# Reordered row moves, a reordered division and single-bank exponentials in the attention stage of a fused two-layer kernel

**Profiler page.** One profiled execution on the slowest core, in us unless ns is written; L12 is line 12 of the kernel. 1 busy time (PEld: TensorE's weight loads), 2 busy tenths in 40 slices (PEclk: granted clock), 3 DMA queues, 4 the chain that ended last, 5 costly groups with the idle time before them and its releaser, 6 DMA issues. The chain is left out here.

```text
span 2113.7 us, 51643 instructions
## 1 busy us (share of the span) xinstructions
PE 2002.6 (95%) x17928; PEld 1761.5 (83%) x17928; DVE 1386.9 (66%) x2818; ACT 1146.5 (54%) x2123; POOL 961.1 (45%) x1062
## 2 busy tenths in 40 slices
PE   7999978999999999979979999999899999999997
PEld 7999976667666676659979999999888888888886
DVE  7888956777777877875646776788654444444452
ACT  6777755666666676655543333344354445454442
POOL 0000012355655665556644444444255656565653
PEclk9999987999999999979989999999999999999998
DMA  8767721233333433239964444544244454445442
GB/s 292 265 261 267 262 70 45 78 113 98 118 123 104 124 121 104 86 100 301 305 219 145 149 152 142 176 148 151 99 93 114 95 112 97 111 95 112 95 84 30
DMA packets 148258, 298.65 MB, mean 141 GB/s; under 512 B 27377, under 2 KB 78322, under 8 KB 141810
## 3 DMA queue, kind: packets, MB, share of 16 engines
q1 hardware_dynamic: 98034, 186.18, 26.6%
q0 software_dynamic: 50048, 110.14, 20.2%
HBM read 187.17 MB, written 95.42 MB: 134 GB/s over the span
## 5 line engine op out<-in xcount | busy, mean ns | idle before, releaser
L1081 POOL TENSOR_SCALAR_AFFINE_SELECT weights_diag<-weights_diag 128x512 f32<-128x512 f32 x256 | 155.4, 634 | 227.9 <-ACT weights_diag L1179 227.8
L1292 DVE TENSOR_REDUCE neg_max<-ring 128x4 f32<-128x1024 f32 (+1 forms) x192 | 232.6, 1214 | 32.5 <-PE ring L1778 32.0
L3096 DVE TENSOR_TENSOR ex_hid<-ex_up_ps,gelu 128x512 f32<-128x512 f32 x128 | 86.9, 688 | 173.0 <-ACT gelu L3006 173.0
L3006 ACT ACTIVATE gelu<-ex_gate_ps 128x512 f32<-128x512 f32 x128 | 76.2, 595 | 188.4 <-PE ex_up_ps L62 188.4
L2429 POOL DMA_INDIRECT picked_rows<-results,lo_row_now x128 | 134.0, 1047 | 56.3 <-issue 29.8
L2958 POOL DMA_INDIRECT out<-c0n,row_put x64 | 100.9, 1577 | 115.5 <-ACT c0n L3022 105.4
L1089 POOL DMA_INDIRECT sorted_rows<-h_sb,row_now x128 | 126.6, 989 | 53.0 <-issue 32.2
L60 PE MATMUL ex_down_ps<-ex_dn_lo,ex_hid_hi 128*128 128x256 f32 x512 | 145.1, 283 | 2.8 <-issue 2.8
L61 PE MATMUL ex_down_ps<-ex_dn_hi,ex_hid_lo 128*128 128x256 f32 x512 | 145.1, 283 | 0.0
L62 PE MATMUL ex_down_ps<-ex_dn_hi,ex_hid_hi 128*128 128x256 f32 x512 | 145.0, 283 | 0.0
L360 POOL DMA_DIRECT2D c<-c_sb x31 | 17.1, 552 | 273.7 <-DVE c_sb L430 273.7
(11 more groups left out here) (457 smaller groups left out, 7848.8 us busy)
## 6 DMA issues: line engine op xcount, KB each, us to landing
ug_raw<-in_w_ug SPq DMA_DIRECT2D x32, 1028.0 KB, 5.0
dn_raw<-in_w_dn SPq DMA_DIRECT2D x32, 640.0 KB, 5.1
q_t<-sorted_rows SPq DMA_DIRECT2D x136, 128.0 KB
moe_w<-in_expert_gu SPq DMA_DIRECT2D x16, 1024.0 KB, 4.9
results<-c0n POOLq DMA_DIRECT2D x33, 256.0 KB
x_raw<-in_x_t SPq DMA_DIRECT2D x32, 256.0 KB, 5.1
c0n<-c SPq DMA_DIRECT2D x32, 256.0 KB, 4.1
c0r<-c SPq DMA_DIRECT2D x32, 256.0 KB
```

What stands on the lines that cost most here:

```text
L1081: nc.gpsimd.affine_select(part, part, [[0, G], [1, P]], ALU.is_ge, 0.0, base=0, channel_multiplier=-1).then_inc(kept_done, 1)
L1292: nc.vector.tensor_reduce(out, src, AX_X, ALU.max, negate=True).then_inc(max_done, 2)
L3096: nc.vector.tensor_tensor(hid[f % 2][:], up_ps[f % 2][:], gelu[f % 2][:], ALU.mult).then_inc(hid_done, 1)
```

**Old kernel.**

| what | value |
|---|---|
| time, median of 3 runs | 2109.98 us (2107.86 to 2115.45) |
| profiled execution, its own time | 2115.36 us |
| profiled execution, span | 2113.7 us |
| mean granted TensorE clock | 0.963 |
| busy over the span: PE, DVE, ACT, POOL | 95%, 66%, 54%, 45% |
| busy in 630 to 730 us (of 100 us): PE, DVE, ACT, POOL | 95.94, 76.92, 69.33, 58.77 |

**Computes.**

```python
def _gqa(x, wq, wk, wv, wo):
    q = (x @ wq.T).reshape(B, S, N_HEADS, HEAD_DIM)
    k = (x @ wk.T).reshape(B, S, N_KV_HEADS, HEAD_DIM)
    v = (x @ wv.T).reshape(B, S, N_KV_HEADS, HEAD_DIM)
    k = jnp.repeat(k, n_rep, axis=2)
    v = jnp.repeat(v, n_rep, axis=2)
    attn = jnp.einsum('bqhd,bkhd->bhqk', q, k) * scale
    attn = jnp.where(causal, attn, jnp.float32(-jnp.inf))
    attn = jax.nn.softmax(attn, axis=-1)
    out = jnp.einsum('bhqk,bkhd->bqhd', attn, v).reshape(B, S, C)
    return out @ wo.T
...
h = x + _gqa(_rmsnorm(x, attn_norm_w), wq, wk, wv, wo)      # x: _L0_cond_ref(x, cond_8, ...)
out = h + _moe(_rmsnorm(h, ffn_norm_w), gate_w, expert_w)   # top 2 of 8 experts
...
x = x + _L0_ffn_ref(_L0_cond_ref(x, ...), ...)
x = x + _L1_ffn_ref(_L1_cond_ref(x, ...), ...)              # low-rank layer, then 16 experts and a shared one
```

**Modification.** There are three edits, all in the attention phase. On SyncE, the eight transfers of move_beside_low of a batch were issued in one block after the loads of c0r and x_sb, the store of the sums and the load of c0n; now they are issued as four pairs, one ahead of c0r, one between c0r and x_sb, one ahead of the store and one ahead of the load of c0n. On VectorE, the division of the second half of the heads now stands ahead of the second maximum of round 1 instead of behind it. On ScalarE, each exponential of two banks is now two exponentials of one bank, each waiting for its own bank and each announced by itself; TensorE, in the scores of rounds 1 and 2, waits for bank after bank instead of once for the pair.

```diff
--- before.py
+++ after.py
@@ -726,14 +726,14 @@
             even, odd = slice(32 * g, 32 * g + HD), slice(32 * g + HD, 32 * g + HALF)
             sp.dma_start(q_t[even, 0, 1:G:2, :], q_t[odd, 0, 0:G:2, :]).then_inc(self.heads_in[b % 2], 16)
 
-    def move_beside_low(self, sp, b, q_t):
-
-        sp.wait_ge(self.q_lo_done, b + 1)
+    def move_beside_low(self, sp, b, q_t, g):
+
+        if g == 0:
+            sp.wait_ge(self.q_lo_done, b + 1)
         q_t = q_t.bitcast(F32)
-        for g in range(NKV):
-            even, odd = slice(32 * g, 32 * g + HD), slice(32 * g + HD, 32 * g + HALF)
-            sp.dma_start(q_t[even, 1, 1:G:2, :], q_t[odd, 0, 0:G:2, :]).then_inc(self.heads_in[b % 2], 16)
-            sp.dma_start(q_t[odd, 1, 0:G:2, :], q_t[even, 0, 0:G:2, :]).then_inc(self.heads_in[b % 2], 16)
+        even, odd = slice(32 * g, 32 * g + HD), slice(32 * g + HD, 32 * g + HALF)
+        sp.dma_start(q_t[even, 1, 1:G:2, :], q_t[odd, 0, 0:G:2, :]).then_inc(self.heads_in[b % 2], 16)
+        sp.dma_start(q_t[odd, 1, 0:G:2, :], q_t[even, 0, 0:G:2, :]).then_inc(self.heads_in[b % 2], 16)
 
 
 def beside(nc, out, width, rows, toks, weights, start):
@@ -961,12 +961,14 @@
 
         @block.sync
         def _(sp):
-            def load_to_add(b):
+            def load_first(b):
 
                 if exists(later(b, -2)):
                     sp.wait_ge(a_free, per_a("out_proj", b) + 1)
                     alone(sp)
                 sp.dma_start(c0r[b[1] % 2][:], c0[bass.ds(times(1, b, 0), 1)].rearrange("b p t d -> (b p) t d")).then_inc(c0r_in[b[1] % 2], 16)
+
+            def load_second(b):
                 n = b[1] % 4
 
                 until(sp, sum_out[n], 16 * turn4(b))
@@ -1023,14 +1025,22 @@
                     front.load(sp, 2)
                 if exists(i):
                     move_shift(i, 0)
+                def move_beside_low(g):
+                    if exists(later(i, 2)):
+                        front.move_beside_low(sp, i[1] + 2, q_t[(i[1] + 2) % 4], g)
+
+                move_beside_low(0)
                 if exists(later(i, -1)):
-                    load_to_add(later(i, -1))
+                    load_first(later(i, -1))
+                move_beside_low(1)
+                if exists(later(i, -1)):
+                    load_second(later(i, -1))
+                move_beside_low(2)
                 if exists(later(i, -3)):
                     store(later(i, -3))
+                move_beside_low(3)
                 if exists(later(i, 5)):
                     front.load(sp, i[1] + 5)
-                if exists(later(i, 2)):
-                    front.move_beside_low(sp, i[1] + 2, q_t[(i[1] + 2) % 4])
                 if exists(later(i, 1)):
                     move_shift(later(i, 1), 1)
                 if exists(later(i, 3)):
@@ -1041,7 +1051,8 @@
                     load_later(i[1] - 12)
 
             over_batches(body)
-            load_to_add((0, B - 1))
+            load_first((0, B - 1))
+            load_second((0, B - 1))
             for s in range(STEPS):
                 load_rows(s)
                 if s == 7:
@@ -1174,9 +1185,9 @@
 
             def exps(b, r, h):
                 tile = (weights_diag1[b[1] % 2], weights_diag0, weights_full)[r]
-                act.wait_ge(turned_done[2 * h], times(3, b, r + 1))
-                act.wait_ge(turned_done[2 * h + 1], times(3, b, r + 1))
-                nc.scalar.activation(tile[:, 2 * h:2 * h + 2, :], slot_pair(2 * r, h)[:], ACT.Exp).then_inc(exp_done, 2)
+                for g in range(2 * h, 2 * h + 2):
+                    act.wait_ge(turned_done[g], times(3, b, r + 1))
+                    nc.scalar.activation(tile[:, g, :], slot(2 * r, g), ACT.Exp).then_inc(exp_done, 1)
 
             def second_odds(b):
                 act.wait_ge(pick_step, pair_times(PICKS, b, 12))
@@ -1617,11 +1628,10 @@
                     inverse_sums(i, 1)
                 if picks:
                     mark_both(m_pick)
-                if has_scores:
-                    maxima(s, 1, 1)
                 if has_before:
                     divide(i, 1)
                 if has_scores:
+                    maxima(s, 1, 1)
                     split_max(s, 1)
                 if has_next:
                     front.keep_kv(dve, i[1] + 3, k_t[(i[1] + 3) % 4], v[(i[1] + 3) % 4])
@@ -1766,8 +1776,8 @@
                     for rest in range(2):
                         for g in range(NKV):
                             rows = slice(32 * g, 32 * g + (HALF if rest else HD))
-                            if r and c == 0 and not rest and g == 2:
-                                until(pe, exp_done, no_more_than(times(12, i, 4 * r + 2), 12 * B))
+                            if r and c == 0 and not rest and g >= 2:
+                                until(pe, exp_done, no_more_than(times(12, i, 4 * r + g - 1), 12 * B))
                             nc.tensor.matmul(slot(2 * r + 1, g)[:, c * keys:(c + 1) * keys], q_t[n][rows, rest, j, q * P:(q + 1) * P],
                                              k_t[n][1 + j % 2 if rest else 0][rows, 0:keys], start=(c == 0 and not rest), stop=False)
                 for n in range(NKV):
```

**Predicted.** The prediction took TensorE to bound the attention stage, nearly always busy with short waits. From 2110 us it took 3 us for dividing first, counting transfers and finer release as zero: 2107 us, between 2097 and 2118.

**Effect.** New time over old: 1.0072, so slower.

The changed kernel takes 2131.44 us (median of 10 runs, 2127.87 to 2134.28); the kernel before, run beside it, 2115.81 us (10 runs, 2107.86 to 2123.90). The ratio is 1.0072, 95% interval 1.0055 to 1.0090: slower by 0.7%, 15.6 us between the medians. The profiled execution has a span of 2127.9 us at a mean granted clock of 0.955, where before it was 2113.7 us at 0.963.

The account below looks back on a forecast made before the run.

Parts of the forecast that it names:

- only reordered: VectorE's work ahead of the keys' last copy: only its order changes, so in such batches TensorE's wait moves to there.
- TensorE's wait for the divided heads o: Attention stage, VectorE releasing TensorE: 7.0 us over 25 batches, 0.28 us each; dividing first removes at most 9 us over 32.
- a third of that wait, 3 us, as a gain: Dividing first on VectorE: of at most 9 us over 32 batches, 3 us was kept as saved.
- The moves of rows: Transfers needed one batch later, with slack before and after; issuing them between the large transfers was worth nothing.
- ScalarE's finer exponentials: Single-bank exponentials on ScalarE: idle time covers the added work, and the finer release to TensorE counts as zero.
- ScalarE's extra work: Attention stage: six pairs of exponentials by single banks cost about 0.17 us more each, about 1.0 us per batch.
- the second bank end about 0.1 us later than the pair did: Exponentials on ScalarE: the finer release helps TensorE only at two banks because of this; counted as zero.
- The way to a slower kernel that the prediction named: ScalarE's extra 1.0 us delays VectorE's splits by some 0.35 us per batch, giving 2121 us; slower had chance 0.14.

**Why the prediction was wrong.**

**The main cause.** Dividing the second half of the heads ahead of the second maximum makes the kernel slower, and by the estimate below it does so mostly through TensorE's clock. With this edit alone in the kernel before, the time was 2134.25 us beside 2118.66 (ratio 1.0067, against 1.0072 for the whole change); with this edit alone taken out of the changed kernel it was 2115.08 us (0.9981). The edit puts two results of VectorE right ahead of the instructions that need them, and so the last copy of the keys, at the end of that chain, comes later. TensorE then stands idle for about 0.5 us in one piece between the queries and the turn of the maxima, the next work that needs the copy, and the granted clock is at 1.2 GHz for 71.7 us of 24 batches instead of 47.8. With that idle time filled by four needless products of TensorE, and VectorE as late as ever, the time was 2115.20 us (0.9985) and the time at 1.2 GHz was 27.3 us.

**How the 12.3 us divide up.** This is an estimate from one profile of each kernel. The 24 batches measured in both profiles take 480.65 instead of 468.34 us. Filling the wait changed 480.65 to 463.58 us while the time at the lower clock went from 71.7 to 27.3 us: 17.1 us for 44.4, or 0.38 us for each us at 1.2 GHz. By that the change's 23.9 us more at the lower clock cost about 9 us. The later keys' copy itself costs 0.30 us in each of the 12 batches in which the routing picks no experts, 3.6 us, and 0.02 us in the 12 others. Together that is 13 us, against 12.3 measured. The same sum for a kernel that it wasn't taken from, the kernel before with 0.39 us of needless work on VectorE in each batch: 10.2 us more at the lower clock and a turn about 0.3 us later in each of 24 batches give 11 us, and 9.8 us were measured.

**The step that failed first: "only reordered".** The prediction said that VectorE's work ahead of the keys' copy is only put in another order, so that TensorE's wait for the divided heads o moves down its list to the turn of the maxima, and it kept a third of that wait, 3 us, as a gain. The wait did move, and all of it: the 7.0 us for o vanished. But it grew, from 7.9 to 13.1 us over 24 batches at the two places together, since the order is not neutral. A VectorE instruction that needs the result of the one just ahead of it started 0.28 us behind a reciprocal where an independent one started after 0.16, and 1.25 us behind a maximum where the others started after 1.08 to 1.14. The old order had slipped an instruction that needs neither result between each such pair; the new one has two pairs back to back, and 1.57 us became 1.87. The batch that the prediction read, at 616 us, is one with picks, in which the turn came only 0.02 us later; in the batches without picks it came 0.30 us later. The page "VectorE: DVE Perf Modes" of the Trainium skill, section "The DRAIN you can't avoid", says of a chain of eight copies that a semaphore after each costs nothing extra, and also that an operation which is not held starts earlier. The traces agree with the second, and the first doesn't carry over to this chain: here the need for the result costs 0.11 to 0.17 us each time, and the measurement decides.

**The step that was missing: the clock.** The sum held no term for it. Waits of 0.28 us at the queries and 0.05 us at the turn, as means over 24 batches, became one of 0.55 us, and the sum took a wait to cost its length. But in the changed kernel each batch in which the clock fell took 20.0 us and more, where the others took 18.7 to 19.0; before, these were 19.8 to 20.3 and 18.4 to 19.2. The page "TensorE: Matmul & The Clock Gate" of the Trainium skill, section "What's actually happening", says that the lower clock is the default and that activity releases it. The runs agree: the one that added work to TensorE, in the place of idle time, has 0.963 as its granted clock, and the changed kernel, with the idle time there, 0.955.

**What the number is made of.** The measured 2131.44 us lies above the range of 2097 to 2118 us, 24.4 us from the likeliest 2107. Of these, 15.6 us are the loss and 3 us the gain that the sum counted on; 5.8 us come from where it began, 2110 us as the median of three runs, where ten runs gave 2115.81.

**What held.** The moves of rows were said to be worth nothing, and ScalarE's finer exponentials to be hidden. Both together, without the edit of the division, gave a ratio of 0.9981 (0.9966 to 0.9995): no loss, and perhaps a small gain; what each is worth alone was not measured. The size of ScalarE's extra work was wrong, though: 0.17 us for each of six pairs was expected, 1.0 us per batch, and 0.07 us for a pair was measured, since two neighbours overlap. (The prediction also let the second bank end about 0.1 us later than the pair did, where its own rows give 0.17.) That the time still counts as the same, to which the prediction gave 0.62, says nothing for its reasoning: the sum had the sign wrong. The way to a slower kernel that the prediction named, ScalarE delaying VectorE's splits, was not the one that came: the edit of the division alone, with ScalarE as before, is as slow as the whole change.

**What stays open.** Whether the clock falls more because the idle time lies in one piece or because there is more of it isn't settled. With 0.39 us of needless work put on VectorE in the kernel before, TensorE waited as long in all (0.56 us per batch at the queries and the turn, against 0.55 in the changed kernel) but in two places; the turn came later by about 0.3 us in every batch, and the time at the lower clock was 58.0 us in its one profile, between 47.8 and 71.7; the time was 2127.66 us (1.0046). In batches with picks the chain was as long before the change as after it; there VectorE's split of the maxima ended 0.03 us behind GpSimd's masking of the weights in nine of 12 batches, but no run shows that the one held the other. And with the split moved behind the reductions of v the gap behind the maximum was not hidden, since the reductions waited for ScalarE's copy of the keys (2130.04 us, 1.0056).

**What to carry to other kernels.**

On an engine that runs its list in order, putting an instruction right behind the one whose result it needs can cost time that an independent instruction between them would have hidden (0.11 to 0.17 us for each pair here), so an exchange of two neighbours is judged by all the pairs that it makes, up to the result that another engine waits for. Where TensorE's clock comes and goes within a stage, a wait need not be worth its length: compare the granted clock of the stage ahead of and behind a change, and price what it adds to the time at 1.2 GHz. Filling the wait with needless products is a quick way to tell the cost of the clock from the cost of the delay.

**What the runs showed of the hardware.**

- Needless work on TensorE made the kernel faster: four products per batch, 0.63 us in the timeline, took the changed kernel from 2131.44 us (1.0072 of the kernel before) to 2115.20 us (0.9985).
- One us at 1.2 GHz cost 0.38 us of time in this phase, by an estimate from two profiles (17.1 us for 44.4 us), not the 0.5 us that it would cost if all of TensorE's time went with the clock.
- A VectorE instruction that needs the result of a 128x1024 maximum started 1.24 to 1.25 us behind it in all 48 cases; most independent ones started after 1.08 to 1.14 us.
- Two exponentials of one bank each, side by side, took 1.09 us against 1.02 us for one exponential of both banks; splitting an instruction of this size cost 0.07 us.
